# Residual rows added on TensorE into the kept blocks' PSUM banks, two frame groups to a bank

**Trace summary.** One profiled execution on the slowest core, in us unless ns is written; L12 is line 12 of the kernel. 1 busy time (PEld: TensorE's weight loads), 2 busy tenths in 40 slices (PEclk: granted clock), 3 DMA queues, 4 the chain that ended last, 5 costly groups with the idle time before them and its releaser, 6 DMA issues.

```text
span 273.8 us, 5969 instructions
## 1 busy us (share of the span) xinstructions
PE 238.7 (87%) x2008; PEld 226.6 (83%) x2008; DVE 169.4 (62%) x527; ACT 129.9 (47%) x258; POOL 130.2 (48%) x174
## 2 busy tenths in 40 slices
PE   6989989999863043989999999999999999999784
PEld 5789667999753032889999999999999999999784
DVE  5505699999898999838534433446454544544592
ACT  5804785787733000032223256675766666663033
POOL 2020700376661022568877757777776767542000
PEclk9966999999985555699999999999999999999979
DMA  6999000941106990197115111121211142100968
GB/s 165 390 299 295 25 0 4 376 201 42 42 18 177 390 321 10 32 377 284 44 56 153 56 54 42 53 54 52 54 50 54 52 131 61 41 26 25 266 203 243
DMA packets 19157, 35.72 MB, mean 130 GB/s; under 512 B 3718, under 2 KB 11831, under 8 KB 18904
## 3 DMA queue, kind: packets, MB, share of 16 engines
q1 hardware_dynamic: 16048, 28.76, 31.9%
q0 software_dynamic: 3008, 6.56, 8.2%
q10 hardware_dynamic: 72, 0.02, 0.0%
HBM read 26.67 MB, written 8.66 MB: 129 GB/s over the span
## 4 chain that ended last, share of the span: by engine, by line
PE 71%; DVE 16%; DMA 4%; issue 2%; ACT 2%; POOL 1%; SPq 1%; DVEq 0%; ACTq 0%
PE ps L1024 16%; PE ps L1009 15%; PE ps L1003 15%; PE ps L902 4%; PE ps L1074 3%; DVE region_a L1330 3%; DMA xg<-x2tab_dram,idx 2%; DMA wvx<-in_wvx_dram 2%; PE ps L781 2%; PE ps L801 2%; PE ps L1059 2%; PE ps L989 2%; PE ps L923 2%; PE ps L869 1%; PE ps L870 1%
## 5 line engine op out<-in xcount | busy, mean ns | idle before, releaser
L1442 DVE TENSOR_TENSOR hT<-sil,ps 128x512 f32<-128x512 f32 x48 | 33.0, 688 | 64.8 <-ACT sil L726 47.4
L569 POOL DMA_INDIRECT yk_dram<-yg,to x46 | 48.8, 1062 | 28.7 <-DVE yg L1457 25.4
L563 POOL DMA_INDIRECT xg<-x2tab_dram,idx x48 | 48.2, 1005 | 18.7 <-issue 14.3
L1024 PE MATMUL ps<-wall,hT 128*128 (+1 forms) x384 | 51.1, 276 | 0.0
L1024 PEld LDWEIGHTS ps<-wall,hT 128*128 128x128 f32 x384 | 46.7, 192 | 0.2 <-issue 0.2
L719 ACT ACTIVATE xTb<-ps 128x128 f32<-128x128 f32 x48 | 13.3, 278 | 66.1 <-PE ps L989 66.0
L733 ACT ACTIVATE w_up<-wall 128x1024 f32 x32 | 33.8, 1057 | 12.9 <-issue 12.9
L1009 PE MATMUL ps<-xTb,w_up 128*128 128x128 f32 x256 | 33.8, 275 | 0.0
L1003 PE MATMUL ps<-xTb,w_up 128*128 128x128 f32 x256 | 33.8, 275 | 0.0
L726 ACT ACTIVATE sil<-ps 128x512 f32<-128x512 f32 x48 | 28.1, 585 | 10.7 <-PE ps L1003 10.7
L1009 PEld LDWEIGHTS ps<-xTb,w_up 128*128 128x128 f32 x256 | 31.2, 192 | 0.0
(11 more groups left out here) (225 smaller groups left out, 410.2 us busy)
## 6 DMA issues: line engine op xcount, KB each, us to landing
wall<-in_wexp_dram SPq DMA_DIRECT2D x16, 768.0 KB, 8.5
region_b<-yk_dram SPq DMA_DIRECT2D x6, 448.0 KB, 4.5
yk_dram<-blank SPq DMA_DIRECT2D x8, 280.0 KB
out_dram<-wall SPq DMA_DIRECT2D x8, 256.0 KB, 2.7
ids_wide<-in_ids_dram SPq DMA_DIRECT2D x1, 1792.0 KB, 11.5
wvx<-in_wvx_dram SPq DMA_DIRECT2D x2, 516.0 KB, 6.9
wo<-in_wo_dram SPq DMA_DIRECT2D x2, 512.0 KB, 5.8
region_b<-in_pick_dram SPq DMA_DIRECT2D x1, 896.0 KB, 6.8
```

What stands on the lines that cost most here:

```text
L563: pool.indirect_dma_start(xg[:, b % NG8, :], None, x2tab, bass.IndirectOffsetOnAxis(idx[:, b:b + 1], 0))\
L569: pool.indirect_dma_start(yk_dram, bass.IndirectOffsetOnAxis(to[:, b:b + 1], 0), yg[:, b % 4, :], None)\
L1024: last = mm(ps[:, 4 + b % 2, 0:D], hT[:, b % 2, c * SL:(c + 1) * SL], w[:, c * D:(c + 1) * D], start=c == 0, stop=c == HC - 1)
L1442: dve.tensor_tensor(hT[:, b % 2, :], sil[:, b % 2, :], ps[:, 2 + b % 2, :], ALU.mult).then_inc(s["gate_done"], 1)
```

**Timings so far.**

| | us |
|---|---|
| median of 3 runs | 275.92 (274.52 to 276.58) |
| profiled execution: its own time | 275.94 |
| profiled execution: its span | 273.8 |
| busy TensorE / VectorE / ScalarE / GpSimd | 238.7 / 169.4 / 129.9 / 130.2 |

**Computes.**

```python
def _L0_ffn_ref(x, Wr, br, Wgate, bgate, W1, W3, W2):
    xf = x.reshape(-1, D)
    tw = _routing_weights(xf, Wr, br, Wgate, bgate)   # at most 2 groups of 4, 2 experts in each
    out = jnp.zeros_like(xf)
    for e in range(E):
        h = jax.nn.silu(xf @ W1[e]) * (xf @ W3[e])
        out = out + tw[:, e:e + 1] * (h @ W2[e])
    return out.reshape(B, T, D)

h = _L0_tok_ref(x, ...)                     # depends only on (frame, class): 2 x 33 x 16 = 1056 rows
h = h + _L0_attn_ref(_layernorm(h), ...)
h = h + _L0_ffn_ref(_layernorm(h), ...)     # the changed part adds up this line
return h                                    # (2, 2048, 128)
```

**Patch.** The four VectorE additions of PSUM and `yr` are gone. TensorE adds `yr` itself: after the two products of a window it multiplies the window's `yr` by the 112 x 112 identity into the same PSUM sum. A bank now holds two windows, not three, so the kept products fill banks 0 to 5. Banks 4 and 5 were those of the experts' results, so the last two windows (bank 5) wait for the last block's result to be read. VectorE's sum of a pair reads PSUM directly in place of `ys`, after `kept_done`. The picks' banks are renumbered to match.

```diff
@@ -71,7 +71,7 @@
 NEG = -1.0e30
 
 
-PICK_BANKS = (6, 7, 4, 5, 0, 1, 2, 3)
+PICK_BANKS = (6, 7, 0, 1, 2, 3, 4, 5)
 QK_BANKS = (3, 6, 0, 1, 2, 4, 3, 0, 5, 4, 6, 7)
 FIRST_QK = 10
 PROJECTIONS = [(n, part) for n in range(N3) for part in (0, 2, 1, 3)]
@@ -376,7 +376,7 @@
         xh_saved logit_done logit_saved wins_set lexp2_ready lexp2_done tw_ready act_own hb_ready
         blank_set masks_set mask_ready place_done rows_ready first_ready list_done idx_ready
         over_ready list2_done idx2_ready expert_ready ident_set up_ready xg_turned xg_saved h1_done silu_done h3_done gate_done
-        y_done yg_ready tab_in tok_ready code_ready h2_in yk_clear yr_in rows_in places_set kept_done pair_added sum_ready to_ready oh_done  pick_done ow_act""".split()
+        y_done yg_ready tab_in tok_ready code_ready h2_in yk_clear yr_in rows_in places_set kept_done sum_ready to_ready oh_done  pick_done ow_act""".split()
         s = {n: sem(n) for n in names}
         out_done = [sem(f"out_done{i}") for i in range(2)]
         w_in = [sem(f"w_in{e}") for e in range(0, E, 2)]
@@ -1050,16 +1050,26 @@
                 back(b)
 
             pe.wait_ge(s["places_set"], KEPT)
-            for i, places in enumerate((place_first, place_last)):
-                b = NB - KEPT + i
-                pe.wait_ge(s["yg_ready"], b + 1)
-                for w in range(NW):
-                    of, at = divmod(w, NWIN)
-                    at = of * CB + at * FPW * V
-                    last = mm(ps[0:WROWS, w // TPW, (w % TPW) * D:(w % TPW + 1) * D], places[:, at:at + WROWS], yg[:, b % 4, :],
-                              start=i == 0, stop=i == KEPT - 1, skip_group_check=True)
-                    if i == KEPT - 1 and w % TPW == TPW - 1:
-                        last.then_inc(s["kept_done"], 1)
+            def add_up(i, places, w):
+
+                of, at = divmod(w, NWIN)
+                at = of * CB + at * FPW * V
+                mm(ps[0:WROWS, w // 2, (w % 2) * D:(w % 2 + 1) * D], places[:, at:at + WROWS], yg[:, (NB - KEPT + i) % 4, :],
+                   start=i == 0, stop=False, skip_group_check=True)
+
+            pe.wait_ge(s["yg_ready"], NB - 1)
+            for w in range(NW - 2):
+                add_up(0, place_first, w)
+            pe.wait_ge(s["yg_ready"], NB)
+            for w in range(NW - 2, NW):
+                add_up(0, place_first, w)
+            pe.wait_ge(s["yr_in"], 16 * B)
+            for w in range(NW):
+                add_up(1, place_last, w)
+                last = mm(ps[0:WROWS, w // 2, (w % 2) * D:(w % 2 + 1) * D], ident[0:WROWS, 0:WROWS], yr[:, w, :],
+                          start=False, stop=True, skip_group_check=True)
+                if w % 2:
+                    last.then_inc(s["kept_done"], 1)
             pe.wait_ge(s["oh_done"], OHC)
             def pairs_for(g):
 
@@ -1487,19 +1497,13 @@
                     dve.tensor_scalar((place_first, place_last)[i][:, :], row_ids, idx_f[:, i:i + 1], None, ALU.is_equal)\
                        .then_inc(s["places_set"], 1)
 
-            for q in range(NW // TPW):
-                ws = slice(q * TPW, (q + 1) * TPW)
-                dve.wait_ge(s["yr_in"], 16 * B)
-                dve.wait_ge(s["kept_done"], q + 1)
-                dve.tensor_tensor(ys[:, ws, :], ps[0:WROWS, q, 0:TPW * D].rearrange("p (w n) -> p w n", n=D), yr[:, ws, :],
-                                  ALU.add).then_inc(s["pair_added"], 1)
-            dve.wait_ge(s["pair_added"], NW // TPW)
             for p in range(NW // 2):
                 ws = slice(2 * p, 2 * p + 2)
                 of = yk[p % 4]
                 dve.wait_ge(yk_in[p], 16)
                 link(dve.tensor_tensor(of[:, :, 0:2, :], of[:, :, 0:2, :], of[:, :, 2:4, :], ALU.add))
-                link(dve.tensor_tensor(ys[:, ws, :], ys[:, ws, :], of[:, :, 0, :], ALU.add))
+                dve.wait_ge(s["kept_done"], p + 1)
+                link(dve.tensor_tensor(ys[:, ws, :], ps[0:WROWS, p, 0:2 * D].rearrange("p (w n) -> p w n", n=D), of[:, :, 0, :], ALU.add))
                 dve.tensor_tensor(ys[:, ws, :], ys[:, ws, :], of[:, :, 1, :], ALU.add).then_inc(s["sum_ready"], 1)
```

**Effect.** Faster: a run takes 1.0% less time than it did.

The changed kernel took 273.21 us (4 runs), the kernel before 276.23 us beside it: ratio 0.9898, interval 0.9849 to 0.9947. Run once more later, with 12 runs against 17, it gave 0.9940 (0.9905 to 0.9975), 273.76 against 275.46 us; one of the 17 was a slow run, over 1.5% above the fastest, and the ratio leaves it out. The profiled execution took 273.56 us with a span of 271.7 us, against 275.94 and 273.8.

What follows compares the result with a forecast made beforehand. The prediction took TensorE to set the end in the last 21 us, its end moving from 270.03 to about 268.2: 275.92 - 1.8 = 274.1 us, taken as 274.2, range 273.2 to 275.6.

Steps and rivals of the forecast that it cites:

- The idle time and the clock: TensorE at the kernel's end: 2.6 us of identity products without a pause, then picks 7.15 us, not 9.06; gain 1.8 us.
- VectorE keeps ahead: VectorE's pair sums in the tail: 1.53 us each, the sixth ready near 265.7, when the picks need it at 267.3.
- its way to a slower kernel: Last two pairs' loads and stores share a full DMA, one late pair pauses TensorE, clock drops: 277.5 us; chance 0.08.
- The last store: End of the span, after the last copy: the landing of the last store is not shortened.

**Why the prediction was right, and where a step was off.**

**The main cause.** The gain comes from the end of the kernel: from the first product of the kept blocks to the end the kernel before took 20.7 us, the changed kernel 19.2 and 18.95 us in two traces. Before, VectorE added the residual rows to all the kept products and then summed the first pair of windows, while TensorE stood idle for 2.4 us; after that the first picks (the products that pick each token's row) ran at a granted clock of 0.62 and 0.50, and the 64 pick instructions took 9.05 us. Now a pair's sum starts as soon as its own bank is complete and has one addition fewer, TensorE spends 2.7 us on the identity products while VectorE works, and the picks run at full clock: 7.47 us in the second trace. Three kernels, with one trace each, split the gain of 1.5 to 1.75 us. With the new layout, but VectorE still adding the residual rows pair by pair, the stretch took 20.0 us: 0.7 from sums that start early. With that addition left out and nothing in its place it took 18.85 us: another 1.1, from VectorE's shorter work per pair (1.98 us, and 1.56 in the changed kernel). Doing it on TensorE, as the changed kernel does, costs 0.1 to 0.35 of that. In both kernels without identity products the picks ran at a granted clock of 1.00, so the early sums end the long idle time, and the new products are not needed to fill it. Filling it alone gains little: with the same 2.7 us of products added to the old kernel, the clock stayed at 1.00 but the stretch took 20.4 us, because the picks wait for the sums. The medians do not resolve the 0.7 us.

**The idle time and the clock: right.** The forecast took 1.9 us for the slow clock of the picks and set 2.6 us of new products against 2.4 us of idle time, 1.7 to 1.8 us net. 24 kept and 12 identity products took 7.90 us together, where 24 kept ones alone took 5.4 us before. One price was 0.2 us too low: the 64 pick instructions at full clock were put at 7.15 us, and took 7.38 us where they ran without a pause. With an idle time put back (3.09 us, by making the first picks wait for the fourth pair's sum) the granted clock fell to 0.50 again and the 64 instructions took 9.01 us; that kernel took 277.66 us against 273.76. With the fillers in the old kernel the clock stayed at 1.00. The Trainium skill, in TensorE: Matmul & The Clock Gate, under "What's actually happening", says that the throttled clock is the default and that activity releases it; these traces agree in the way back, with 0.50 in the picks after that idle time and 1.00 again from 267 us, with the picks still running.

**VectorE keeps ahead: wrong in this step.** The forecast had the last two of VectorE's six sums some 1.5 us ahead of the picks that need them, from the landing of the first pair of rows alone. The sum that came late was the fifth. The third pair's rows landed at 260.43 us, 7.4 us after their load began, and VectorE waited 1.05 us for them. The last 24 pick instructions started late for it: in that trace the last copy began 15.8 us after the first kept product, against 16.95 before, a gain of 1.2 us and not 1.8. In the second trace VectorE waited 0.94 us for the same rows, the picks ran nearly without a pause, and it was 15.4, a gain of 1.5. The loads and stores of the tail now run one after the other at a DMA share near 1.00, where before there was a lull of 0.37 to 0.62 while the sums were late. The chain that ended last no longer starts in TensorE. Leaving the 2.7 us of identity products out altogether shortens the stretch by 0.1 to 0.35 us only, to 18.85. The forecast named this contention as its way to a slower kernel, but the pauses that it caused were under 0.5 us and the clock did not fall.

**The last store.** It was said to gain nothing. From the start of the last copy to the end took 3.75 us before and 3.42 and 3.54 us after, so 0.2 to 0.3 us came from here and made good part of the pause. That the change brought them is not shown: the same stretch took 3.88 us in the changed kernel with its first picks held back to the third pair's sum.

**The size in the medians.** The first comparison gave 2.8 us less by its ratio (0.9898, 0.9849 to 0.9947), the second, with more runs, 1.7 us (0.9940, 0.9905 to 0.9975). The forecast was 1.7 to 1.8. Both intervals hold it, and the traces put 1.5 to 1.75 us in the changed stretch. The first median, 273.21 us, lay only 0.01 us inside the stated 273.2 to 275.6 us, which is luck, and its ratio is just over 1% faster, to which the forecast gave a chance of only 0.15. The rest of the first difference lies within the spread of the unchanged part: the stretch ahead of the first kept product took 251.2 to 253.2 us in eight traces of the same code. Part of this spread goes with the clock of an early stretch. In five of the traces, the kernel before and both of the changed kernel among them, the granted clock fell to 0.50 between 14 and 16.5 us and stayed there until 24 to 27 us, and the first kept product began at 252.2 to 253.2 us; in the other three it stayed at 1.00, with the same work, and that product began at 251.2 to 252.4 us. Over the whole execution the five had a mean clock of 0.913 to 0.918, the three 0.936 to 0.944. Of the changed kernel's twelve runs in the second comparison six had a mean clock of 0.937 to 0.943, with a median of 272.7 us, and six of 0.916 to 0.918, with 274.4 us; in the first comparison three of its four runs were of the faster kind. So the first difference was probably enlarged by the mix of executions; this is not shown, as of the kernel before only one of those four clocks is on record. The same page and section of the Trainium skill says that the moment of the change varies from run to run with where the first product falls; in these traces the moment varies, between 14 and 16.5 us, and no run shows on what it depends.

**What to carry to other kernels.**

Work can be moved to an engine at more than its cost in busy time, if that engine would have waited for the one it relieves. Here 2.7 us of products on TensorE cost 0.1 to 0.35 us and took additions off VectorE that were worth 1.1 us. Compare both sides together: keeping TensorE busy is worth little (0.3 us here) unless what feeds it comes earlier too. Then look for what the earlier finish runs into: here loads that had time to spare became the start of the chain, and 2.7 us less of work on TensorE would give no more than 0.35 us.

**What was not expected of the hardware.**

The clock did not fall when the idle time began, but after TensorE was at work again. In the changed kernel with its first picks held back to the fourth pair's sum (busy time by stretch: PE, PEld, DVE, ACT, POOL, granted clock, DMA share, GB/s):

```profile
262.30:262.90 0.60, 0.56 (x5) 0.59 (x6) 0.56 (x2) 0.00 (x0) 0.00 (x0) 1.00 0.04 14
262.90:263.20 0.30, 0.30 (x6) 0.30 (x4) 0.30 (x1) 0.00 (x0) 0.00 (x0) 1.00 0.07 27
263.20:263.50 0.30, 0.30 (x5) 0.30 (x4) 0.27 (x2) 0.00 (x0) 0.00 (x0) 0.89 0.00 0
263.50:263.80 0.30, 0.30 (x3) 0.30 (x3) 0.30 (x2) 0.29 (x1) 0.00 (x0) 0.50 0.00 0
```

The picks resumed at 262.34 us at 1.00, the full 2.4 GHz, and went to 0.50, 1.2 GHz, near 263.5. Pauses of up to 0.82 us between groups of picks, three in the variant in which VectorE adds the residual rows, left it at 1.00 at this end of the kernel. Which of the four loads in flight lands late also changes between executions: the third pair's in both traces of the changed kernel, the fourth's in the one in which the first picks wait for the third sum.
